# A round's first score products moved back, between the two halves of a first layer

## The chip, the cores and the metric

The kernel runs on one core of one Trainium2 chip. The metric is the device time of one execution in microseconds (us); lower is better.

## The reference

`x` holds 2048 samples of 40 fields with 64 numbers each. For each of the 780 pairs of fields the elementwise product is formed; a small network scores it, a softmax over the pairs weights the products, and a linear map takes their weighted sum to one number. Everything is float32.

```
inner  = x[:, ROW, :] * x[:, COL, :]                    # 2048 x 780 x 64
h      = relu(einsum('bpe,he->bph', inner, W1) + b1)     # first layer
logits = einsum('bph,oh->bpo', h, W2) + b2               # score
attn   = softmax(logits, axis=1)
y      = sum(inner * attn, axis=1) @ Wl.T + bl
```

## The kernel before

Two samples, one from each half of the batch, stand on the two halves of the 128 partitions and are called a duo. A step treats two duos; there are 512 steps (`STEPS`). Thirty-two steps make a round (`ROUND_STEPS`), so there are 16 rounds, and eight steps make a chunk, for which `x` is loaded and transposed at once.

Each engine has its own program, written out by hand, and they meet at semaphores. VectorE forms the products of pairs (`products`, L461 and L454) into a ring of 16 steps. TensorE applies the first layer to them in two halves of 390 pairs (`first_layer(s, half)`, L300), each into one of three slots of PSUM (`slot`). ScalarE empties each slot with a ReLU into `hidden` (L388), a ring of four steps. TensorE then takes the score of the step (`score(s)`, L320): its result goes to row `s % 32` of each 32 rows of `logit_bank`, by a window of weights that is zero except in one column, so that all 32 steps of a round accumulate into the same two banks. The first score of a round has `start=True` and overwrites them.

At the end of a round VectorE waits until the round's last score is done, copies the bank to `logits` (`softmax_of_round`, L493), raises `logits_kept`, and goes on with the maximum. ScalarE takes the exponentials some steps later, VectorE the weighted sums later still. The first score of the next round must not begin before that copy is done; that is its wait on `logits_kept`.

TensorE's loop issues for each step both halves of the first layer and then the score of the step before. Behind step 3 of each eight come two more pieces: `turn_chunk` transposes the rows of a chunk to come (L269, 128x128), and `gram_matrix` forms products of fields that the weighted sums need (L282). Their results take a slot each as well, and ScalarE copies them out (L371, L380). A slot is taken in the order of issue, so that each piece waits for the one three before it to be emptied (`wait_for_slot`).

The wait that matters here, from `score`:

```
pe.wait_ge(slots_emptied, count_to("layer", s, 1))
if k == 0 and s:
    pe.wait_ge(logits_kept, s // ROUND_STEPS)
```

One call of `first_layer(s, half)` shows as 16 matmul records in the trace, and one call of `score` as 16.

Of the kernel before, what the change touches and what calls it, by code (L numbers as in the profile page):

```python
# [19 lines left out]
def pair_attention_kernel(nc, x, w1, b1, w2, b2, wl, bl, y):  # L20
# [22 lines left out]
    ROUND_STEPS = 32  # L43
# [22 lines left out]
    with ExitStack() as ctx:  # L66
# [84 lines left out]
        def inner_to(s, half):  # L151


            return 2 + half + (2 * s if s < 2 else 3 * (s // 2) + 2)
# [20 lines left out]
        def count_to(*what):  # L175

            return place[what] + 1

        def banks_of(*what):
            return slot[place[what] % SLOTS]  # L180
# [79 lines left out]
        def _(pe):  # L260
            def wait_for_slot(*what):
                if place[what] >= SLOTS:
                    pe.wait_ge(slots_emptied, place[what] - SLOTS + 1)

            def turn_chunk(n):
                pe.wait_ge(x_loaded[n % 2], 32 * (n // 2 + 1))
                wait_for_slot("turn", n)
                for t in range(TT):
                    last = nc.tensor.transpose(banks_of("turn", n)[:, t * P:(t + 1) * P],  # L269
                                               x_rows[n % 2][:, t, :, :].rearrange("p h e -> p (h e)"), ident[:, :])  # L270
                last.then_inc(slots_filled, 1)

            def gram_matrix(n):
                pe.wait_ge(scaled_ready, n + 1)
                wait_for_slot("gram", n)
                for m in range(GRAM_PAIRS):
                    for j in range(2):
                        duo = 2 * m + j
                        for ab in range(2):
                            rows = slice(ab * EMBED, (ab + 1) * EMBED)  # L280
                            at = ab * BANK + m * FIELDS
                            last = nc.tensor.matmul(  # L282
                                banks_of("gram", n)[j * TILE:j * TILE + FIELDS, at:at + FIELDS],
                                x_scaled[rows, duo * FIELDS:(duo + 1) * FIELDS],
                                xt[n % XT_RING][rows, duo * EXT:duo * EXT + FIELDS], start=True, stop=True,
                                tile_position=(ab * TILE, j * TILE))
                last.then_inc(slots_filled, 1)

            def first_layer(s, half):
                pe.wait_ge(inner_ready, inner_to(s, half))  # L290
                wait_for_slot("layer", s, half)
                banks = banks_of("layer", s, half)
                for j in range(STEP_DUOS):
                    at = (s % INNER_RING) * STEP + j * PAIRS + half * HALF
                    for part in range(2):
                        to = j * TILE + part * QUAD
                        for ab in range(2):
                            rows = slice(ab * EMBED, (ab + 1) * EMBED)
                            of = ab * EMBED + part * QUAD
                            last = nc.tensor.matmul(  # L300
                                banks[to:to + QUAD, ab * BANK:ab * BANK + HALF],
                                w1_block[rows, of:of + QUAD], inner[rows, at:at + HALF], start=True, stop=True,
                                tile_position=(ab * TILE, to))
                last.then_inc(slots_filled, 1)

            def score(s):
                pe.wait_ge(slots_emptied, count_to("layer", s, 1))
                if s == 0:
                    pe.wait_ge(w2_loaded, 2 * 16)
                k = s % ROUND_STEPS  # L310
                if k == 0 and s:
                    pe.wait_ge(logits_kept, s // ROUND_STEPS)
                first = ROUND_STEPS - 1 - k
                for half in range(2):
                    for ab in range(2):
                        g = 2 * half + ab
                        at = half * PAIRS + ab * HALF
                        for j in range(STEP_DUOS):
                            rows = slice(j * TILE, (j + 1) * TILE)
                            last = nc.tensor.matmul(  # L320
                                logit_bank[g * QUAD:(g + 1) * QUAD, j * BANK:j * BANK + HALF],
                                w2_window[rows, first:first + QUAD], hidden[s % RING][rows, at:at + HALF],
                                start=(k == 0), stop=(k == ROUND_STEPS - 1), tile_position=(j * TILE, g * QUAD))
                last.then_inc(steps_scored, 1)
# [11 lines left out]
            warm_up(WARM_UP[1])  # L336
            pe.wait_ge(slots_emptied, count_to("weights", 0))
            for s in range(STEPS):
                first_layer(s, 0)
                first_layer(s, 1)  # L340
                if s:
                    score(s - 1)
                if s in turn_after:
                    turn_chunk(turn_after[s])
                if s in gram_after:
                    gram_matrix(gram_after[s])
# [276 lines left out]
```

## Time and profile before

| | |
|---|---|
| median of 3 runs | 1134.76 us (1134.36 to 1135.56) |
| profiled execution | 1134.35 us |
| its span, first to last instruction | 1132.5 us |
| TensorE busy | 1120.6 us, 99% of the span |
| VectorE busy | 1008.0 us, 89% |
| ScalarE busy | 982.5 us, 87% |
| mean share of TensorE's full clock | 0.996 |

PE is TensorE's matmuls, PEld its weight loads, DVE is VectorE, ACT is ScalarE. Matmuls overlap: eight of them work on parts of the array side by side, and the next ones start before those end. So two rows of the timeline can overlap, and the distance between their starts tells more than their lengths.

### The profile page before, as it was taken

The page shows a single profiled execution, that of the slowest core. Times are in us where ns is not written, and L with a number is a line of the kernel's source. Part 1 is how long each engine was busy: PE and PEld are TensorE (multiplying, and loading weights), DVE is VectorE, ACT ScalarE, POOL GpSimd, SP SyncE. Part 2 cuts the span into 40 slices and gives each one's busy share as a digit, 9 for nine tenths or more (in the row PEclk, how much of TensorE's full clock was granted, in tenths as well). Part 3 has the DMA queues.
Part 4 walks back from the last instruction along what each step waited for, and adds up shares of the span by engine and source line. Part 5 has one row for each costly group of instructions (what it writes and reads, how often), then busy time and mean ns, then how long its engine had stood idle before and what let it go on. Part 6 is the DMA issues. An engine that isn't in the chain of part 4 may idle for free.

```text
span 1132.5 us, 63330 instructions
## 1 busy us (share of the span) xinstructions
PE 1120.6 (99%) x29021; PEld 567.8 (50%) x29021; DVE 1008.0 (89%) x1169; ACT 982.5 (87%) x1220; POOL 0.7 (0%) x6
## 2 busy tenths in 40 slices
PE   9999999999999999999999999999999999999996
PEld 5444444445445444454565444544444644544543
DVE  8999979799797998979899797997979979799792
ACT  6888898888988988888888888888888888898885
POOL 0000000000000000000000000000000000000000
PEclk9999999999999999999999999999999999999998
DMA  3121221222112221222212213131131221212110
GB/s 76 25 68 29 64 41 28 65 41 55 38 30 63 42 56 36 50 45 39 64 29 43 56 34 70 25 68 35 29 69 30 63 41 26 68 35 58 29 18 31
DMA packets 220375, 51.32 MB, mean 45 GB/s; under 512 B 216016, under 2 KB 216016, under 8 KB 220112
## 3 DMA queue, kind: packets, MB, share of 16 engines
q1 hardware_dynamic: 219456, 47.11, 20.3%
q8 instruction: 231, 3.78, 1.4%
q14 instruction: 32, 0.26, 0.1%
q10 hardware_dynamic: 656, 0.16, 0.1%
HBM read 34.11 MB, written 13.12 MB: 42 GB/s over the span
## 4 chain that ended last, share of the span: by engine, by line
PE 98%; DVE 1%; ACT 0%; issue 0%; POOLq 0%; POOL 0%; DVEq 0%; ACTq 0%
PE slot L300 60%; PE logit_bank L320 30%; PE slot L282 4%; PE slot L269 4%; DVE inner L461 1%; PE logit_bank L329 0%; ACT hidden L388 0%; DVE weighted L526 0%; DVE row_max L512 0%; PE slot L353 0%; DVE x_scaled L449 0%; DVE stats L515 0%; DVE weighted L534 0%; DVE part L589 0%; PE slot L358 0%
## 5 line engine op out<-in xcount | busy, mean ns | idle before, releaser
L388 ACT ACTIVATE hidden<-slot,b_col 128x780 f32<-128x780 f32 x1024 | 876.1, 910 | 119.6 <-PE slot L300 119.5
L461 DVE TENSOR_TENSOR inner<-xt 128x1520 f32<-128x1520 f32 (+1 forms) x514 | 876.3, 1732 | 1.1
L300 PE MATMUL slot<-inner,w_block 64*32 64x390 f32 x16384 | 785.6, 488 | 0.7 <-DVE inner L454 0.4
L300 PEld LDWEIGHTS slot<-inner,w_block 64*32 64x32 f32 x16384 | 323.9, 107 | 322.4 <-issue 251.1
L320 PE MATMUL logit_bank<-hidden,w_window 64*32 64x390 f32 x8192 | 447.2, 487 | 0.6 <-ACT hidden L388 0.6
L320 PEld LDWEIGHTS logit_bank<-hidden,w_window 64*32 64x32 f32 x8192 | 160.8, 105 | 178.8 <-ACT hidden L388 77.8
L493 DVE COPY logits<-logit_bank 128x780 f32<-128x780 f32 x15 | 14.6, 970 | 84.1 <-PE logit_bank L320 84.1
L454 DVE TENSOR_TENSOR inner<-xt 128x80 f32<-128x80 f32 x256 | 60.8, 237 | 0.0
L371 ACT COPY xt<-slot 128x640 f32<-128x640 f32 (+1 forms) x65 | 44.5, 686 | 13.7 <-PE slot L269 13.7
L269 PEld LDWEIGHTS slot<-ident,x_rows 128*128 128x128 f32 x320 | 33.9, 141 | 40.3 <-issue 39.4
L282 PE MATMUL slot<-xt,x_scaled 64*40 64x40 f32 x4096 | 52.9, 205 | 0.0
L282 PEld LDWEIGHTS slot<-xt,x_scaled 64*40 64x40 f32 x4096 | 45.4, 117 | 11.2 <-issue 11.2
L380 ACT COPY gram_rows<-slot 128x640 f32<-128x640 f32 x64 | 44.4, 693 | 5.8 <-PE slot L282 0.2
L269 PE MATMUL slot<-ident,x_rows 128*128 128x128 f32 x320 | 49.2, 284 | 0.0
L449 DVE TENSOR_SCALAR x_scaled<-xt,wl_col 128x640 f32<-128x640 f32 x64 | 35.2, 550 | 0.0
L440 DVE COPY xt<-xt 128x320 f32<-128x320 f32 (+1 forms) x64 | 20.7, 323 | 8.7 <-ACT xt L371 8.7
L526 DVE CUSTOM_DVE_ANT_1 weighted<-weight,gram 128x380 f32<-128x380 f32 x32 | 27.9, 872 | 0.0
L401 ACT ACTIVATE weight<-logits,exp_bias 128x390 f32<-128x390 f32 x30 | 18.7, 625 | 0.0
L512 DVE TENSOR_REDUCE row_max<-logit_bank 128x1 f32<-128x390 f32 x2 | 1.1, 559 | 19.0 <-PE logit_bank L320 19.0
L497 DVE TENSOR_REDUCE row_max<-logits 128x2 f32<-128x780 f32 x15 | 14.5, 966 | 0.5
L534 DVE CUSTOM_DVE_ANT_0 weighted<-weight,gram 64x10 f32<-64x10 f32 x64 | 10.8, 168 | 1.0
L401 ACT ACTIVATION_READ_ACCUMULATOR weight<-logits,exp_bias 128x1 f32 x30 | 6.1, 204 | 0.0
(38 smaller groups left out, 32.4 us busy)
## 6 DMA issues: line engine op xcount, KB each, us to landing
x_rows<-in_r_x SPq DMA_DIRECT2D x127, 160.0 KB, 3.1
gram<-gram_dram SPq DMA_DIRECT2D x32, 400.0 KB, 3.7
gram_dram<-gram_rows SPq DMA_DIRECT2D x512, 12.5 KB
gram_dram<-gram_rows SPq DMA_DIRECT2D x256, 25.0 KB
x_rows<-in_r_x ACTq DMA_DIRECT2D x1, 160.0 KB, 3.5
w_rows<-in_L_rec_W SPq DMA_DIRECT2D x2, 16.0 KB, 2.5
wl_col<-in_L_rec_Wl SPq DMA_DIRECT2D x2, 0.2 KB, 2.3
b_col<-in_L_rec_b SPq DMA_DIRECT2D x2, 0.2 KB, 2.3
```

The source lines that it names most:

```text
L269: last = nc.tensor.transpose(banks_of("turn", n)[:, t * P:(t + 1) * P], x_rows[n % 2][:, t, :, :].rearrange("p h e -> p (h e)"), ident[:, :])
L282: last = nc.tensor.matmul(banks_of("gram", n)[j * TILE:j * TILE + FIELDS, at:at + FIELDS], x_scaled[rows, duo * FIELDS:(duo + 1) * FIELDS] ...
L300: last = nc.tensor.matmul(banks[to:to + QUAD, ab * BANK:ab * BANK + HALF], w1_block[rows, of:of + QUAD], inner[rows, at:at + HALF], start= ...
L320: last = nc.tensor.matmul(logit_bank[g * QUAD:(g + 1) * QUAD, j * BANK:j * BANK + HALF], w2_window[rows, first:first + QUAD], hidden[s % R ...
L371: copied = nc.scalar.copy(window_view(xt[n % XT_RING], first * EXT, [[EXT, last - first], [TT, U], [1, TT]]), window_view(banks_of("turn", ...
L380: nc.scalar.copy(gram_rows[n % 2][:, :, :, :].rearrange("p a m n -> p a (m n)"), banks_of("gram", n)[:, :].rearrange("p (a n) -> p a n", a ...
L388: nc.scalar.activation(hidden[s % RING][:, half * PAIRS:(half + 1) * PAIRS].rearrange("p (a n) -> p a n", a=2), banks_of("layer", s, half) ...
L401: nc.scalar.activation(weight[:, j * HALF:(j + 1) * HALF], source, ACT.Exp, bias=exp_bias[:, j:j + 1], accum_out=stats[:, STEP_DUOS + j, r ...
L449: nc.vector.tensor_scalar(x_scaled[:, :].rearrange("p (d f) -> p d f", f=FIELDS), whole[:, :, 0:FIELDS], wl_col[:, 0:1], None, ALU.mult).t ...
L454: nc.vector.tensor_tensor(window_view(inner, to + SHIFTS * SPAN, [[PAIRS, duos], [HALF, 2], [1, LAST]]), window_view(fields, at, [[EXT, du ...
L461: nc.vector.tensor_tensor(window_view(inner, to + half * HALF, [[PAIRS, duos], [SPAN, SHIFTS], [1, SPAN]]), window_view(fields, at + half ...
L526: nc.vector.tensor_tensor_reduce(out=weighted[:, 0:main].rearrange("p (d i) -> p d i", i=SPAN), in0=weight[:, of:of + main].rearrange("p ( ...
```

## The change

In a round's second step TensorE issues no score. The round's first score comes one step later, between the two halves of that step's first layer, and the second score follows at its old place. In the first round the order stays as it was. For a change of round at step 32 the order was L32, S31, L33, S32, L34a, L34b, S33 (L a first layer, a and b its halves, S a score) and becomes L32, S31, L33, L34a, S32, L34b, S33. Nothing else is touched.

```diff
             for s in range(STEPS):
+
                 first_layer(s, 0)
+                if s > ROUND_STEPS and s % ROUND_STEPS == 2:
+                    score(s - 2)
                 first_layer(s, 1)
-                if s:
+                if s and not (s > ROUND_STEPS and s % ROUND_STEPS == 1):
                     score(s - 1)
                 if s in turn_after:
                     turn_chunk(turn_after[s])
```

## Rows read from the trace of the kernel before

**Rows 1.** The page: busy time by engine, and the chain that ended last.
```profile
PE 1120.6 (99%) x29021; PEld 567.8 (50%) x29021; DVE 1008.0 (89%) x1169; ACT 982.5 (87%) x1220; POOL 0.7 (0%) x6
...
PE 98%; DVE 1%; ACT 0%; issue 0%; POOLq 0%; POOL 0%; DVEq 0%; ACTq 0%
```

**Rows 2.** The view of waits: us in total, times, longest us.
```profile
DVE logits L493 <- PE logit_bank L320: 84.1, 15, 6.1
```

**Rows 3.** Timeline of TensorE's matmuls at a change of round: start us, us, engine line.
```profile
217.99 1.52 PE L300 MATMUL slot<-inner,w_block 64*32 64x390 f32 x32
219.30 0.86 PE L320 MATMUL logit_bank<-hidden,w_window 64*32 64x390 f32 x16
219.96 1.52 PE L300 MATMUL slot<-inner,w_block 64*32 64x390 f32 x32
221.39 0.89 PE L320 MATMUL logit_bank<-hidden,w_window 64*32 64x390 f32 x16
222.04 1.55 PE L300 MATMUL slot<-inner,w_block 64*32 64x390 f32 x32
223.35 0.89 PE L320 MATMUL logit_bank<-hidden,w_window 64*32 64x390 f32 x16
224.01 1.55 PE L300 MATMUL slot<-inner,w_block 64*32 64x390 f32 x32
225.32 0.89 PE L320 MATMUL logit_bank<-hidden,w_window 64*32 64x390 f32 x16
226.14 0.77 PE L269 MATMUL slot<-ident,x_rows 128*128 128x128 f32 x5
```

**Rows 4.** Timeline of VectorE in the same stretch; in brackets the idle time before.
```profile
220.27 0.97 DVE L493 COPY logits<-logit_bank 128x780 f32<-128x780 f32 x1 [5.85 <-PE logit_bank L320]
```

**Rows 5.** Timeline of ScalarE in the same stretch.
```profile
219.02 1.71 ACT L388 ACTIVATE hidden<-slot,b_col 128x780 f32<-128x780 f32 x2 [0.25 <-PE slot L300]
220.99 1.71 ACT L388 ACTIVATE hidden<-slot,b_col 128x780 f32<-128x780 f32 x2 [0.26 <-PE slot L300]
223.09 1.71 ACT L388 ACTIVATE hidden<-slot,b_col 128x780 f32<-128x780 f32 x2 [0.39 <-PE slot L300]
```

**Rows 6.** Timeline of TensorE's weight loads in the same stretch.
```profile
218.98 0.15 PEld L320 LDWEIGHTS logit_bank<-hidden,w_window 64*32 64x32 f32 x8 [0.18 <-ACT hidden L388]
...
221.35 0.21 PEld L320 LDWEIGHTS logit_bank<-hidden,w_window 64*32 64x32 f32 x16 [0.59 <-ACT hidden L388]
...
223.03 0.51 PEld L320 LDWEIGHTS logit_bank<-hidden,w_window 64*32 64x32 f32 x16
```

**Rows 7.** Timeline of matmuls at a turn without a change of round before it.
```profile
207.85 0.86 PE L320 MATMUL logit_bank<-hidden,w_window 64*32 64x390 f32 x16
208.64 0.77 PE L269 MATMUL slot<-ident,x_rows 128*128 128x128 f32 x5
```

**Rows 8.** Timeline of matmuls at three other changes of round (of 15).
```profile
359.21 1.72 PE L300 MATMUL slot<-inner,w_block 64*32 64x390 f32 x32
360.82 0.89 PE L320 MATMUL logit_bank<-hidden,w_window 64*32 64x390 f32 x16
...
985.78 1.58 PE L300 MATMUL slot<-inner,w_block 64*32 64x390 f32 x32
987.24 0.89 PE L320 MATMUL logit_bank<-hidden,w_window 64*32 64x390 f32 x16
...
1055.38 1.55 PE L300 MATMUL slot<-inner,w_block 64*32 64x390 f32 x32
1056.82 0.89 PE L320 MATMUL logit_bank<-hidden,w_window 64*32 64x390 f32 x16
```

**Rows 9.** The chain in order of time: the first layers behind three turns.
```profile
192.81 1.47 PE slot L300 x32
...
210.17 1.47 PE slot L300 x32
...
227.66 1.47 PE slot L300 x32
```

## The prediction

> **What bounds the kernel now.** I read the page's busy shares first, then its chain, because a move inside TensorE's program can only pay if TensorE sets the end. It does: TensorE is busy 99% of the span and carries 98% of the chain that ended last [rows 1]. Busy means here "some matmul in flight", so a gap between blocks that the end of the previous matmul covers does not show as idle time. The cost of the order must be read from start to start.
>
> The next view is therefore TensorE's timeline over one change of round, at 220 us, where step 31 of a round ends and step 0 of the next begins [rows 3]. I write L33 for both halves of the first layer of step 33 of such a round (steps counted from the round before), L34a and L34b for the halves of step 34, S32 for the score of step 32. The rows are L32 (217.99), S31 (219.30), L33 (219.96), S32 (221.39), L34, S33, L35, S34 and then the transposes of a turn (226.14). The reader is to see three distances. A score follows its layer pair after 1.31 us (217.99 to 219.30, 222.04 to 223.35, 224.01 to 225.32). A layer follows a score after 0.65 to 0.66 us. Only L33 to S32 is longer: 219.96 to 221.39 is 1.43 us, 0.12 over the usual 1.31.
>
> Why S32 waits: it is the only score with a third wait, on `logits_kept`, since it overwrites the bank whose sums VectorE must first copy away. VectorE's copy begins at 220.27 and takes 0.97 us, to 221.24 [rows 4]. S32's weight loads start at 221.35 and its matmuls at 221.39, after 0.59 us in which the weight path did nothing [rows 6]. The view of waits names an activation as releaser of those loads; that activation is the pair of 219.02, which ends at 220.73 [rows 5], 0.62 us before. What ended last is the copy. VectorE itself could not start it sooner: it had stood idle 5.85 us for S31, and 84.1 us over the 15 copies [rows 2, 4].
>
> The same distance at the other rounds: there are 15 such places, 12 of them at 1.43 us, one at 1.61 (359.21 to 360.82), one at 1.46, one at 1.44 [rows 8]. In the round of 1.61 the matmuls of one block are already spread out more (1.72 us for a pair of halves against 1.52).
>
> **The change, part by part.**
> *Removed: S32 behind L33.* TensorE no longer meets the copy at 221.27. Worth 0.12 x 12 + 0.30 + 0.15 + 0.13 = 2.02 us, if nothing replaces it.
>
> *Added: nothing.* The same sixteen matmul records and sixteen loads of S32 are issued once, behind L34a. It issues no DMA, passes no turn, no product of chunk rows and no queue of SyncE or GpSimd: turns stand at step 35 of this count, behind S34. The condition holds 15 times (steps 34, 66, to 482), once per stall.
>
> *Moved: L34a ahead of S32.* From L33's start at 219.96 the new order gives, by 1.31 for a pair and 0.655 for a half or a score: L34a 221.27, S32 221.93, L34b 222.58, S33 223.24, L35 223.90, S34 225.21. What each must have, with loads 0.33 us ahead of their matmuls as 218.98 stands to 219.30 [rows 3, 6]:
> - L34a needs its slot, which the activation of step 32's second half empties at 220.73; its loads would start at 220.94. Spare 0.21 us. That is the spare every ordinary score has: S31's loads at 218.98 against the activation pair that ended one period earlier (219.02 + 1.71 - 1.97 = 218.76). Its products lie ready: VectorE, at the copy, has made those of step 39.
> - S32 needs the copy, seen by TensorE at 221.35; its loads would start at 221.60. Spare 0.25 us. In the round of 1.61 us its matmuls could start 1.61 us after L33 and would stand 1.97 after it: the lead of the loads shrinks there, but the stall goes.
> - L34b needs the first activation of 220.99, done by about 221.9; loads at 222.25. Spare 0.3 to 0.4.
> - S33 needs the second of them, done at 222.70; loads at 222.91. Spare 0.21, the ordinary one.
>
> All three slots are full for a moment, but no condition comes later than it does in an ordinary step. ScalarE gets L34a earlier than an ordinary first half and goes on without its 0.39 us pause [rows 5]; S32 is next wanted by the activation of step 36, about 6 us later. VectorE's next waits are on L34b and older, which come no later than now. If one spare of 0.21 were gone, that block would slip by what is missing, and I have no row of such a slip in these places except the stall itself.
>
> *A second term, behind the stall.* Before the stall the loads of a block run 0.33 us ahead in groups of eight (218.98), each after a pause; after it they come in unbroken lines, and 0.32 us ahead (223.03 to 223.35), with the block itself lasting 0.89 instead of 0.86 us [rows 3, 6]. This spread stays until the turn, where it is paid: score to first transpose is 0.82 us in this round (225.32 to 226.14) against 0.79 at a turn that follows no stall (207.85 to 208.64) [rows 3, 7]. That is 0.03 x 15 = 0.45 us more, saved if the blocks never lose their step. The chain confirms both terms together: first layer after a turn to the next is 17.36 us without a change of round (192.81 to 210.17) and 17.49 with one (210.17 to 227.66) [rows 9], so 0.13 to 0.15 a round.
>
> The Trainium skill, "TensorE: Matmul & The Clock Gate", Part 2, says that TensorE's queue pulls weight loads ahead of matmuls in flight while matmuls keep program order; the trace agrees with the loads 0.32 us ahead, and by that rule a block whose conditions hold early keeps its lead, which is the 0.03 here.
>
> Sum: 2.02 + 0.45 = 2.47 us from above. I take 2.4, since in the round of 1.61 us the wider spread is then paid at the turn, at least in part. Bounds: 2.0 (stalls alone, hardly less) and 2.5. Against the profiled execution, 1134.35 us for a span of 1132.5, that is 1131.95; its time lies 0.41 under the median of the runs, so **1132.4 us** is forecast for the median, 0.2% less. 0.2% (2.27 us) is about what a measurement of this kernel can tell from no change, so the forecast stands on the edge.
>
> **The rivals.**
> *The stall goes, the step is lost all the same.* S32 now sits between two halves, each block with a condition of its own; if one of them makes its loads start late, even by a little, the blocks spread as now and the turn costs its 0.82. Gain 1.8 (15 x 0.12) to 2.0, time about 1132.9. For it: spares of 0.21 and 0.25 are small. Against it: ordinary scores run on 0.21 all the time. Chance 0.25.
>
> *The stall belongs to S32, not to the copy.* The view of waits does not name the copy; were the 0.12 us a cost of the first product into a bank, or of a third wait, it would move along with S32. Gain 0, time 1134.8. For it: only the missing name. Against it: the loads start 0.11 us after the copy's end in the round shown, and the 1.61 comes in the round whose S31 was spread most, as it should if the copy is the cause. Chance 0.14.
>
> *Slower: a join between the two kinds of block costs something that a pair hides.* In the new order L34a, S32, L34b, S33, L35 follow each other with four joins and single blocks between. The nearest row of a costly join is score to transpose, 0.79 against 0.655: 0.14 us. Four of them less the 0.15 gained make 0.41 us a round, 15 x 0.41 = 6.2 us, time 1140.9. It decides from 0.04 us a join. Against it: score to layer is 0.65 to 0.66 us and layer pair to score 1.31, which is twice 0.655, so these joins cost nothing now [rows 3]; and the old order has four joins in the same stretch too. Chance 0.05.
> The Trainium skill, "TensorEngine Tiling (Array Packing)", Key Properties, says that a change of tiling mode drains the engine; by it only a join between different modes would pay. The trace agrees in that only the join to the 128x128 transposes is longer, and layers and scores both use 64x32.
>
> **How the numbers follow.** Chances: 0.56 for the forecast (1131.9 to 1132.9, with 0.4 for how medians scatter: the runs of before span 1.2 us), 0.25 for the lost step, 0.14 for no effect, 0.05 for dearer joins. Range 1131.7 to 1134.2: the forecast, the lost step and a part of no effect. Faster by over 0.2% needs a median under 1132.49: about seven in ten of the forecast and a quarter of the lost step, 0.46. Slower by over 0.2%: the joins and some chance of a slip I do not see, 0.06. Within 0.2%: 0.48.
>
> **What would show it.** In the changed profile: L33 to L34a 1.31 us, and every other block 0.65 or 0.66 after the one before, at all 15 places; S32's loads 0.33 us ahead of its matmuls instead of 0.04; score to transpose 0.79 in the first turn of a round; 17.35 us between first layers after turns in every case; VectorE's wait for S31 shorter by some 0.15 us a round. The lost step would show as 0.82 at that turn. A distance over 0.66 in front of S32 means that the copy is still met or that the stall is S32's own; over 0.66 at all four joins means the last rival. The prediction is wrong if L34a or S33 turns out to wait for its activation.

## The result and the profile after

The changed kernel takes 1132.28 us (median of 18 runs, 1131.58 to 1133.82), the kernel before 1134.70 (18 runs, 1134.02 to 1135.56): a ratio of 0.9979, interval 0.9973 to 0.9985, or 2.4 us. 1132.4 was forecast. The profiled execution has a span of 1130.7 us against 1132.5.

The timeline of the changed kernel's TensorE at the same change of round as [rows 3], with the columns of there:

```profile
219.33 0.86 PE L320 MATMUL logit_bank<-hidden,w_window 64*32 64x390 f32 x16
219.99 2.17 PE L300 MATMUL slot<-inner,w_block 64*32 64x390 f32 x48
221.95 0.86 PE L320 MATMUL logit_bank<-hidden,w_window 64*32 64x390 f32 x16
222.61 0.86 PE L300 MATMUL slot<-inner,w_block 64*32 64x390 f32 x16
223.27 0.86 PE L320 MATMUL logit_bank<-hidden,w_window 64*32 64x390 f32 x16
223.92 1.52 PE L300 MATMUL slot<-inner,w_block 64*32 64x390 f32 x32
225.23 0.86 PE L320 MATMUL logit_bank<-hidden,w_window 64*32 64x390 f32 x16
226.02 0.77 PE L269 MATMUL slot<-ident,x_rows 128*128 128x128 f32 x5
```

The row with x48 is L33 and L34a together: three halves from 219.99 to 221.95, 1.96 us or 3 x 0.655. L34b comes 0.66 behind S32, S33 0.66 behind that, and the transposes 0.79 behind S34, as at a turn far from a change of round [rows 7]. From L33 to the transposes it is 6.03 us, against 6.18 before [rows 3].

S32's weight loads, the copy and ScalarE of the changed kernel in that stretch, each from its engine's timeline:

```profile
221.63 0.15 PEld L320 LDWEIGHTS logit_bank<-hidden,w_window 64*32 64x32 f32 x8 [0.18 <-issue]
```

```profile
220.30 0.97 DVE L496 COPY logits<-logit_bank 128x780 f32<-128x780 f32 x1 [5.85 <-PE logit_bank L320]
```

```profile
221.02 3.47 ACT L391 ACTIVATE hidden<-slot,b_col 128x780 f32<-128x780 f32 x4 [0.26 <-PE slot L300]
224.95 1.72 ACT L391 ACTIVATE hidden<-slot,b_col 128x780 f32<-128x780 f32 x2 [0.46 <-PE slot L300]
```

S32's loads run 0.32 us ahead of its matmuls, after an ordinary pause of 0.18 us in place of 0.59 [rows 6]. The copy is what it was [rows 4] and ends at 221.27, 0.36 us before those loads. ScalarE takes four activations in a row and pauses later. All 15 changes of round have L33 to S32 at 1.97 us and score to first transpose at 0.79 to 0.81.

The chain gives the rounds' rhythm, here at the gram products behind four turns:

```profile
192.09 0.76 PE slot L282 x64
...
209.44 0.76 PE slot L282 x64
...
226.79 0.76 PE slot L282 x64
...
244.16 0.76 PE slot L282 x64
```

The distances are 17.35, 17.35 and 17.37 us; the second one holds a change of round and was 17.49 before [rows 9]. The third holds the exponentials behind a change of round, and was 17.37 before as well.

### The profile page after: what moved, and what is told of

Read it like the earlier page. It is cut to its first block, busy times and chain, and to the rows that moved or that the text cites. A ratio compares the mean times of both kernels' runs of the same rounds, so it can differ in the third digit from the quotient of the medians.

```text
span 1130.7 us, 63330 instructions
## 1 busy us (share of the span) xinstructions
PE 1119.2 (99%) x29021; PEld 558.1 (49%) x29021; DVE 1008.4 (89%) x1169; ACT 982.5 (87%) x1220; POOL 0.7 (0%) x6
## 4 chain that ended last, share of the span: by engine, by line
PE 98%; DVE 1%; ACT 0%; issue 0%; POOLq 0%; POOL 0%; DVEq 0%; ACTq 0%
PE slot L300 60%; PE logit_bank L320 30%; PE slot L282 4%; PE slot L269 4%; DVE inner L464 1%; PE logit_bank L329 0%; ACT hidden L391 0%; DVE weighted L529 0%; DVE row_max L515 0%; PE slot L356 0%; DVE x_scaled L452 0%; DVE stats L518 0%; DVE weighted L537 0%; DVE part L592 0%; PE slot L361 0%
## 5 line engine op out<-in xcount | busy, mean ns | idle before, releaser
L300 PEld LDWEIGHTS slot<-inner,w_block 64*32 64x32 f32 x16384 | 315.7, 107 | 331.6 <-issue 288.6
L329 PE MATMUL logit_bank<-ident 128*128 128x128 f32 x24 | 4.9, 382 | 1.5 <-POOL ident L256 1.5
```

The source lines that it names most:

```text
L300: last = nc.tensor.matmul(banks[to:to + QUAD, ab * BANK:ab * BANK + HALF], w1_block[rows, of:of + QUAD], inner[rows, at:at + HALF], start= ...
```

## The experiments

Each is compared with runs of the kernel before beside it on the same chip; its median over those runs is 1134.5 to 1134.9 us. Code cuts leave out what `...` stands for. A ratio is to the kernel before, with its 95% interval.

**A shorter copy, in the order of before.** VectorE copies half of the columns. The cut leaves out that the kept logits are set to zero once at the start.

```diff
-  nc.vector.tensor_copy(logits[...], logit_bank[...][:, :, 0:HALF]).then_inc(logits_kept, 1)
+  nc.vector.tensor_copy(logits[...][:, :, 0:195], logit_bank[...][:, :, 0:195]).then_inc(logits_kept, 1)
```

> The order of before, but VectorE copies only columns 0 to 194 of the 390 of each bank before it raises the signal for the next round (the other columns of the kept logits stay zero, so the result is not the reference's). The copy should take about half of 0.97 us plus a fixed part, 0.5 to 0.6 us, and end 0.4 us sooner. If the copy is what S32 waited for: the distance from L33 to S32 is 1.31 us at all 15 places, loads stay 0.33 us ahead, score to first transpose is 0.79 us, and the time is that of the changed order, 1132.3 us (1131.9 to 1132.7). If the 0.12 us belong to S32 itself (a first product into a bank, or a third wait): still 1.43 us at the 15 places and 1134.7 us.

1133.21 us, ratio 0.9985 (0.9976 to 0.9993). TensorE's and VectorE's timeline:

```profile
220.00 1.52 PE L302 MATMUL slot<-inner,w_block 64*32 64x390 f32 x32
221.32 0.86 PE L322 MATMUL logit_bank<-hidden,w_window 64*32 64x390 f32 x16
...
225.25 0.86 PE L322 MATMUL logit_bank<-hidden,w_window 64*32 64x390 f32 x16
226.04 0.77 PE L271 MATMUL slot<-ident,x_rows 128*128 128x128 f32 x5
```

```profile
220.32 0.57 DVE L497 COPY logits<-logit_bank 128x390 f32<-128x390 f32 x1 [5.85 <-PE logit_bank L322]
```

The copy takes 0.57 us, L33 to S32 is 1.32, the turn 0.79. With S32 where it always was, the stall is gone at 14 of the 15 places (the last has 1.48 us, behind blocks that were already uneven): it belonged to the copy. The time fell by 1.7 us, less than the 2.4 expected, and 1133.21 lies outside the 1131.9 to 1132.7 that I had written down; the intervals of this run and of the change overlap.

**A copy shorter by a little**, by the same edit with columns 0 to 319, so that S32's matmuls are in time and its loads not.

> The order of before with a copy of columns 0 to 319 of each bank (the other kept logits stay zero, so the result is not the reference's). It should take about 0.82 us and end 0.15 us sooner: the matmuls of S32 are then just in time, but their loads can not run 0.33 us ahead. This tells the two terms of my sum apart. My theory: L33 to S32 is 1.31 to 1.32 us, the loads 0.03 us ahead, the blocks last 0.89 us until the turn, and score to first transpose stays 0.82 us: gain 15 x 0.12 = 1.8 us, 1132.9 us, about 0.4 over the changed order. If the spread has nothing to do with the lost lead, the transpose stands at 0.79 us and the time is 1132.4 us.

1133.02 us, ratio 0.9983 (0.9974 to 0.9992). Matmuls, loads and copy:

```profile
219.63 1.52 PE L302 MATMUL slot<-inner,w_block 64*32 64x390 f32 x32
220.95 0.86 PE L322 MATMUL logit_bank<-hidden,w_window 64*32 64x390 f32 x16
...
224.88 0.87 PE L322 MATMUL logit_bank<-hidden,w_window 64*32 64x390 f32 x16
225.68 0.77 PE L271 MATMUL slot<-ident,x_rows 128*128 128x128 f32 x5
```

```profile
220.89 0.22 PEld L322 LDWEIGHTS logit_bank<-hidden,w_window 64*32 64x32 f32 x16 [0.45 <-ACT hidden L390]
221.28 0.16 PEld L302 LDWEIGHTS slot<-inner,w_block 64*32 64x32 f32 x8 [0.17 <-issue]
```

```profile
219.95 0.83 DVE L497 COPY logits<-logit_bank 128x640 f32<-128x640 f32 x1 [5.85 <-PE logit_bank L322]
```

The first loads lead by 0.06 us only, yet L33 to S32 is 1.32, S32 lasts 0.86 and not 0.89, the next block's loads are 0.32 ahead again, and the turn stands at 0.80. So it is at 13 of the 15 places; two in uneven stretches have 1.58 and 1.74 us. So my reason for the second term fell: a lead cut this far costs nothing by itself. At the stalls the spread, and its 0.03 us at the turn, came where matmuls themselves were held up. That 1133.0 us is what I had forecast (1132.9) is luck: the rows show the other outcome, whose time was 1132.4. The rest went in pauses elsewhere, counted below.

**A longer copy, in either order.** Before the copy that counts stands another one to a spare tile.

```diff
+  nc.vector.tensor_copy(spare[...], logit_bank[...][:, :, 0:HALF])
   nc.vector.tensor_copy(logits[...], logit_bank[...][:, :, 0:HALF]).then_inc(logits_kept, 1)
```

> The order of before, and VectorE copies the banks twice in a row (first to a spare tile) before it raises the signal: the signal comes about 1.0 us later. My theory: the stall of 0.12 us becomes 1.12 us at each of 15 places, L33 to S32 2.43 us, 15 us more, 1149.7 us. VectorE itself has 5.85 us of idle time in front of the copy, so that its own delay costs nothing. If the stall is not the copy's: 1134.7 us.

> The changed order with the same two copies. My theory: the half layer between hides 0.655 us of them, so S32 starts 2.43 us after L33, 0.46 us late, then 0.03 us at the turn: 15 x 0.49 = 7.4 us over the changed order, 1139.7 us, and 10 us less than the old order with two copies. The cover is worth exactly one half of a first layer where the copy is long. If ScalarE's or the slots' spares are the next bound, S33 or L34b slips too and it is slower than 1140.5 us.

Old order: 1148.25 us, ratio 1.0117 (1.0101 to 1.0132). TensorE and VectorE:

```profile
221.70 1.52 PE L301 MATMUL slot<-inner,w_block 64*32 64x390 f32 x32
224.01 0.89 PE L321 MATMUL logit_bank<-hidden,w_window 64*32 64x390 f32 x16 [0.79 <-DVE logits L496]
```

```profile
222.01 0.97 DVE L494 COPY spare<-logit_bank 128x780 f32<-128x780 f32 x1 [5.85 <-PE logit_bank L321]
222.90 0.96 DVE L496 COPY logits<-logit_bank 128x780 f32<-128x780 f32 x1
```

New order: 1138.47 us, ratio 1.0035 (1.0023 to 1.0047). TensorE and VectorE:

```profile
220.99 2.17 PE L301 MATMUL slot<-inner,w_block 64*32 64x390 f32 x48
223.30 0.89 PE L321 MATMUL logit_bank<-hidden,w_window 64*32 64x390 f32 x16
223.95 0.89 PE L301 MATMUL slot<-inner,w_block 64*32 64x390 f32 x16
```

```profile
222.19 0.96 DVE L499 COPY logits<-logit_bank 128x780 f32<-128x780 f32 x1
```

Both forecasts were about 1.3 us too high, since the second copy follows the first after 0.89 us and not 1.0: L33 to S32 is 2.31 us in both orders (13 and 14 of the 15 places; the others are 2.49 to 2.77). Of that the old order hides 1.31 (stall 1.00) and the new 1.96 (stall 0.35). The difference is 0.65 us a round, one half of a first layer, and the medians differ by 9.8 us, which is 15 x 0.65. In the old order the row of S32's matmuls now names VectorE as releaser, with TensorE idle for 0.79 us before it; the rows of its loads still name an activation, in both orders. And all blocks behind S32 keep 0.65 or 0.66 us: nothing else was met.

**A whole step instead of a half.**

```diff
                 first_layer(s, 0)
-                if s > ROUND_STEPS and s % ROUND_STEPS == 2:
-                    score(s - 2)
                 first_layer(s, 1)
+                if s > ROUND_STEPS and s % ROUND_STEPS == 2:
+                    score(s - 2)
```

> S32 stands a whole step further back, behind L34b and right before S33, instead of between the halves. My theory: the half step already hides the copy with 0.25 us to spare, so nothing more is gained: 1132.3 us (1131.9 to 1132.7), all blocks of a change of round 0.655 us after the one before. Rival, that joins between single halves cost something or that the small spares of the half step are now and then missed: this one is faster than the half step by 0.3 us or more.

1134.75 us, ratio 0.9998 (0.9989 to 1.0007): a miss, the gain is gone. Matmuls, loads and activations, and the length of one activation (ns, shortest, median, longest):

```profile
219.91 2.97 PE L300 MATMUL slot<-inner,w_block 64*32 64x390 f32 x64
222.65 1.55 PE L320 MATMUL logit_bank<-hidden,w_window 64*32 64x390 f32 x32
```

```profile
221.23 0.15 PEld L300 LDWEIGHTS slot<-inner,w_block 64*32 64x32 f32 x8 [0.18 <-issue]
221.97 0.21 PEld L300 LDWEIGHTS slot<-inner,w_block 64*32 64x32 f32 x16 [0.59 <-issue]
```

```profile
220.94 3.32 ACT L391 ACTIVATE hidden<-slot,b_col 128x780 f32<-128x780 f32 x4 [0.26 <-PE slot L300]
```

```profile
L391 ACT ACTIVATE hidden<-slot,b_col x1024: 900/911/949, 8.2 to 1121.4; 128x780 f32<-128x780 f32 x171
```

Four halves take 2.74 us, 0.12 over 4 x 0.655. The loads of the fourth, L34b, start at 221.97 after 0.59 us of nothing. There are three slots; L34b's is L33's first, whose activation begins at 220.94. Activations overlap in the trace; one alone shows 0.91 us, so it ends at 221.85, and the loads follow 0.11 to 0.12 us later, as at all 15 places. In the order of before, and in the changed one, a score stands somewhere among these four halves and gives that activation 0.655 us more. So the whole step trades a wait for VectorE for a wait for ScalarE. That it is of the same size is chance. The changed kernel starts L34b's loads at 222.28, 0.35 us behind the end of that activation (221.93), so they can come 0.24 us earlier; the whole step asks for 0.655. Of the 0.41 us that is missing the lead of the loads takes 0.30 (0.33 to 0.03), and about 0.12 is left. The rows of before would have given the same.

**The same move elsewhere**, at steps 10, 18 and 26 of each round.

```diff
-                if s > ROUND_STEPS and s % ROUND_STEPS == 2:
+                if s % CHUNK_STEPS == 2 and s % ROUND_STEPS != 2:
                     score(s - 2)
                 first_layer(s, 1)
-                if s and not (s > ROUND_STEPS and s % ROUND_STEPS == 1):
+                if s and not (s % CHUNK_STEPS == 1 and s % ROUND_STEPS != 1):
                     score(s - 1)
```

> The same move at 48 other places (steps 10, 18 and 26 of each 32) and not at the change of round, where the order of before stays. My theory: the move itself costs and brings nothing, the 15 stalls stay, 1134.7 us (1134.3 to 1135.1), with 0.65 to 0.66 us between all blocks at the 48 places. Rival of dearer joins: 48 places at four joins of 0.04 us or more, 7.7 us or more, 1142 us and up. Rival that a score further back by itself helps: under 1134.2 us.

1134.13 us, ratio 0.9992 (0.9984 to 1.0001). One of the 48 places, and a change of round, in TensorE's timeline:

```profile
238.89 0.87 PE L320 MATMUL logit_bank<-hidden,w_window 64*32 64x390 f32 x16
239.55 0.87 PE L300 MATMUL slot<-inner,w_block 64*32 64x390 f32 x16
240.20 0.86 PE L320 MATMUL logit_bank<-hidden,w_window 64*32 64x390 f32 x16
```

```profile
219.41 1.52 PE L300 MATMUL slot<-inner,w_block 64*32 64x390 f32 x32
220.84 0.89 PE L320 MATMUL logit_bank<-hidden,w_window 64*32 64x390 f32 x16
```

Every join at the 48 new places is 0.65 or 0.66 us, and the change of round still shows 1.43 (14 of 15 at 1.43 or 1.44, one at 1.78). The move by itself costs nothing; dearer joins are ruled out. The time is 0.1 us under what I set as the edge for a gain of its own, with an interval that holds 1, so by time alone that is not excluded; the rows show none.

**All scores half a step back**, the first of a round one half more, behind the pair of the first layer. It asks whether more cover brings more. The cut is against the changed kernel.

```diff
                 first_layer(s, 0)
-                if s > ROUND_STEPS and s % ROUND_STEPS == 2:
+                if s > 1 and (s == 2 or s % ROUND_STEPS != 2):
                     score(s - 2)
                 first_layer(s, 1)
-                if s and not (s > ROUND_STEPS and s % ROUND_STEPS == 1):
-                    score(s - 1)
+                if s > 2 and s % ROUND_STEPS == 2:
+                    score(s - 2)
...
+            score(STEPS - 2)
             score(STEPS - 1)
```

> Every score stands half a step further back, between the halves two steps on, and the first score of a round one half more, behind the pair, so that the copy has its time again. My theory: ordinary scores lose nothing today but about 0.016 us once a round, behind the two exponentials, where activations run late; with half a step more cover that goes: 0.2 to 0.3 us in all against the changed order, 1132.0 us (1131.6 to 1132.5), not to be told from it by time; 17.35 us instead of 17.37 in the second period between turns of a round. If activations were met more often than the profile shows, more than 0.5 us is gained. If the spares of slots are what counts, blocks slip and it is slower than the changed order.

1132.19 us, ratio 0.9976 (0.9967 to 0.9985). Its chain, at the gram products:

```profile
191.65 0.76 PE slot L282 x64
...
208.99 0.76 PE slot L282 x64
...
226.79 0.76 PE slot L282 x64
...
244.12 0.76 PE slot L282 x64
```

Periods of 17.34 (first) and 17.33 (third) against 17.35 and 17.37 in the changed kernel; the second, 17.80, holds a pause of 0.46 us of the kind told of at the end. The 0.02 us a round behind the exponentials went as I had thought, and another 0.01 a period with it, which I had not foreseen. For a timed comparison I ran it again beside the changed kernel.

> The changed kernel once more, as it stands, beside the run with all scores half a step back, so that the two can be compared on one chip: 1132.3 us (1131.9 to 1132.8).

> All scores half a step back, once more. Its first profile shows 17.34, 17.34, 17.34 and 17.34 us for the four periods of a round against 17.35, 17.37, 17.35 and 17.35 in the changed order, 0.07 us a round or 1.1 us in all, less 0.4 us for the two scores left over at the end. Theory: 0.7 us faster than the changed kernel beside it, 1131.6 us. Rival: that the periods are as good as equal and random pauses decide, no difference.

The changed kernel: 1133.04 us, ratio 0.9983 (0.9974 to 0.9992), above the 1131.9 to 1132.8 expected. All scores back: 1132.13 us, ratio 0.9977 (0.9969 to 0.9986), against 1131.6 expected. It is 0.9 us ahead of the changed kernel here, where 0.7 was expected, and was 0.1 ahead of the first result; the intervals overlap, so its lead is seen in the rows and not settled by time.

**All scores back, the first of a round too**, so that the last score of a round and the first of the next stand as close as before. The cut is against the kernel above.

```diff
-                if s > 1 and (s == 2 or s % ROUND_STEPS != 2):
+                if s > 1:
                     score(s - 2)
                 first_layer(s, 1)
-                if s > 2 and s % ROUND_STEPS == 2:
-                    score(s - 2)
```

> All scores half a step back, the first of a round too, so that the last score of a round and the first of the next stand 1.97 us apart again, with one step of first layer between them, as in the order of before. If the stall is the distance from a round's last score over the copy to the next one (2.09 us from start to start before), it comes back: 0.12 us at 15 places and some spread, 1.8 to 2.2 us over the other version with all scores back, 1133.6 us. If the stall came from the place of S32 right behind a layer pair, with the activations, it does not come back: 1131.6 us.

1134.33 us, ratio 0.9997 (0.9988 to 1.0006). Loads and copy:

```profile
223.25 0.21 PEld L320 LDWEIGHTS logit_bank<-hidden,w_window 64*32 64x32 f32 x16 [0.55 <-issue]
```

```profile
222.16 0.97 DVE L495 COPY logits<-logit_bank 128x780 f32<-128x780 f32 x1 [6.91 <-PE logit_bank L320]
```

This is 2.2 us over the kernel above on the same chip; 1.8 to 2.2 was expected. The copy ends at 223.13 and the loads start 0.12 us later (at all 15 places), after 0.55 us of nothing. Here the score stood half a step further behind its activations, which had ended 1.5 us before, so they can not be the cause; what counts is that only one step of first layer lies between the last score and the next.

## Why the prediction was right

**What bounds it, and what S32 waited for.** Right. The copy was met in the order of before, not when it was shorter, for longer when it was doubled, and again when the two scores came as close in another order. The view's own releaser was an activation (or nothing); reading when it had ended was what found the copy. The trace of before shows it too: S32's loads start 0.12 us behind the copy's end at all 15 places, also in the round with the longest stall, whose loads and copy are these:

```profile
360.79 0.21 PEld L320 LDWEIGHTS logit_bank<-hidden,w_window 64*32 64x32 f32 x16 [0.56 <-ACT hidden L388]
```

```profile
359.70 0.97 DVE L493 COPY logits<-logit_bank 128x780 f32<-128x780 f32 x1 [6.10 <-PE logit_bank L320]
```

The same 0.12 us stands at every place of both long-copy runs.

**The first term, 2.02 us.** Right. All 15 places now have 1.97 us from L33 over three halves to S32; S32's spare of 0.25 us was there (0.36 from the copy's end to the loads, less 0.12).

**The moved half and its spares.** Right for this change: L34a, L34b and S33 came in time in the changed kernel and even with 0.35 us of stall in front. But "no condition comes later than in an ordinary step" was said too lightly. It holds because S32 still stands between the third and the fourth half. One half further, the slots take back all of it, and I forecast that wrongly. The spares of the blocks that wait for an activation were also put too high: they were counted to its end, and the loads of L34b followed that end by 0.11 us where they did wait, so that its 0.3 to 0.4 is 0.24.

**The second term, 0.45 us.** The size was right (0.79 at the turn), its reason was not. I laid it to weight loads losing their lead, and drew that from the order of loads and matmuls; with the lead cut to 0.06 us and no stall it did not appear. That 0.45 us came back all the same is luck as far as the reason goes.

**The sum.** Of 2.4 us, the first comparison shows 2.4, the second 1.5, with overlapping intervals; the spans differ by 1.8. The rhythm gives 15 x 0.15 and the one longer stall, 2.5 us. What lies between is pauses at places that are not those of the change. I added up by how much each of the 62 stretches between gram products exceeds the median of its place in the round, where it does so by over 0.04 us: 0.55 us in the kernel before (0.25 of it the longer stall), 1.04 and 1.37 in the two profiles of the changed kernel, 1.52 and 2.22 with the shorter copies. With them the spans close to 0.1 us: 15 x 0.15 less the 0.49 more of pauses is 1.8, the difference of the spans. The shorter copies keep the order of before and have the most, so the changed order is not what brings them; why the one profile of before has the fewest stays open.

**Signs that did not come.** VectorE's wait for S31 was to be shorter by some 0.15 us a round. It is not:

```profile
DVE logits L496 <- PE logit_bank L320: 83.8, 15, 5.9
```

Against 84.1 us before [rows 2], 14 of the 15 waits are 5.85 us as before. Nor is the period behind a change of round 17.35: it stays 17.37. Neither was in the sum.

**The rivals.** The lost step: its time, 1132.9, lies within what the second comparison allows, but its sign in the profile, 0.82 at the turn, is not there (0.79 to 0.81). The stall as S32's own: refuted by the shorter copy. Dearer joins: refuted by the 48 places.

## What to carry to other kernels

On an engine that looks 99% busy, read the distances between the starts of like blocks; a block that comes 0.12 us late once in 32 steps does not show in the busy shares, and the price of its cure can be told beforehand from the same rows. When the view names a releaser that had long been done, take the end of every candidate and see which stands at one fixed distance from the late start at all places; here that was VectorE's copy, 0.12 us. Move the waiting block by as much as the wait needs and no more: each place further back takes cover from another buffer, whose spare can be read from the same rows beforehand. A pair of runs in which the suspected wait is made long, in both orders, gives the cover of a move far more sharply than a comparison of the two kernels themselves.

## What was not expected of the hardware

Two copies of VectorE, one behind the other, start 0.89 us apart while each shows 0.97 us (222.01 and 222.90), so the second begins before the first is shown as ended; the reduction that reads the copy's result came 1.00 us after the copy's start.

TensorE makes short pauses for which no engine is named. In the changed kernel's loads near 38 us:

```profile
38.19 0.11 PEld L300 LDWEIGHTS slot<-inner,w_block 64*32 64x32 f32 x1 [0.22 <-issue]
38.55 0.51 PEld L300 LDWEIGHTS slot<-inner,w_block 64*32 64x32 f32 x23 [0.26 <-issue]
```

A load of a first layer stands alone there, and the next follow 0.36 us later. Pauses of this kind lengthen a few of the 62 stretches of each profile by 0.05 to 0.8 us; the larger ones are as large as the cure of two rounds or more. In part they have fixed places: the stretch that starts near 574 us is longer by 0.08 to 0.31 us in the kernel before, in both profiles of the changed one and in the six runs with shorter or longer copies, a whole step or the move elsewhere, and in none of the three with all scores back, which all have one of 0.46 or 0.47 us near 209 us. In part they do not: the two profiles of the changed kernel share two of their lengthened stretches. They may be part of the scatter of some 2 us between runs of one kernel; neither that nor their cause was looked into.
